# The long convolution's activations stored by channel, and its products widened to 96 or 128 columns

### What is the reference?

```python
x = x + attn_a(_layernorm(x))       # token mix, two projections, a scan, a projection
x = x + ffn(_layernorm(x))          # one of 8 matrices for each position
x = x + attn_b(_layernorm(x))       # below
x = x + ffn(_layernorm(x))

def attn_b(x, A_re, A_im, log_dt, C_re, C_im, D, W_out, b_out, gamma, beta):
    ...                                             # K: 256 taps for each of 128 channels
    Kf = jnp.fft.rfft(K, n=2 * L, axis=-1)
    uf = jnp.fft.rfft(x, n=2 * L, axis=1)
    y = jnp.fft.irfft(uf * Kf.T[None], n=2 * L, axis=1)[:, :L]   # causal convolution, L = 256
    y = y + x * D
    y = jax.nn.gelu(y)
    y = y @ W_out + b_out
    y = y[..., :H] * jax.nn.sigmoid(y[..., H:])
    ...                                             # layer norm of y
```

### Which lines change?

The float16 activations get another order in the same storage: channel outermost, then half, part and sequence, so that the 64 values of a channel are contiguous. A product reads 128 contiguous columns (the channel and the next) or 96, in place of 64, 32, 32 and 16; columns that belong to the next channel or to nothing are not read from PSUM. The 64 values behind the last channel are set to zero. A channel takes 128 PSUM columns in place of 64, so a half of a group takes two banks, and the ring has four places in place of eight; the sum of hi and lo is done in two instructions, one for each half of the sequence.

```diff
-        bank = [ctx.enter_context(nc.psum_tensor(f"bank{i}", [P, 512], F32)) for i in range(8)]
+        banks = ctx.enter_context(nc.psum_tensor("bank", [P, 8 * 512], F32))
+        bank = [banks[:, 512 * i:512 * (i + 1)] for i in range(8)]
...
-        u_both = u_space[:, 0:S * B].bitcast(F16).rearrange("p (c b f d) -> p c b f d", c=2, b=B, f=HALVES)
-        u_hi, u_lo = (u_both[:, k, :, :, :] for k in range(2))
+        u_flat = u_space.bitcast(F16)
+        u_hi, u_lo = (u_flat[:, 0:2 * S * B].rearrange("p (d f c b) -> p c b f d", c=2, b=B, f=HALVES)[:, k] for k in range(2))
...
+            link(nc.vector.memset(u_flat[:, 2 * S * B:2 * S * B + 4 * B], 0.0))
...
                 if n >= 4:
                     dve.wait_ge(s["gelu_done"], n - 3)
-                parts = bank[n % 8][:, :].rearrange("p (h c x) -> p x h c", h=HALF, c=2)
-                nc.vector.tensor_reduce(conv_sum[:, n % 4, :, :], parts, AXX, ALU.add).then_inc(s["summed"], 1)
+                parts = banks[:, 1024 * (n % 4):1024 * (n % 4 + 1)].rearrange("p (h r f c b) -> p f b h c r", h=HALF, r=2, f=HALVES, c=2)[..., 0]
+                for f in range(HALVES):
+                    i = nc.vector.tensor_reduce(conv_sum[:, n % 4, f * B:(f + 1) * B, :], parts[:, f], AXX, ALU.add)
+                i.then_inc(s["summed"], 1)
...
-                    if n >= 8:
-                        pe.wait_ge(s["summed"], n - 7)
+                    if n >= 4:
+                        pe.wait_ge(s["summed"], n - 3)
                     for j in range(HALF):
                         jj = HALF * part + j
                         far, near = toep[g % TSLOTS][:, 0:P, jj, :], toep[g % TSLOTS][:, P:S, jj, :]
-                        o = bank[n % 8][:, j * 4 * B:(j + 1) * 4 * B].rearrange("p (c f b) -> p c f b", c=2, f=HALVES)
-                        u = u_both[:, :, :, :, GROUP * g + jj].rearrange("p c b f -> p c f b")
-                        mm(o, near[:, :, 0], u, start=True, stop=False)
-                        mm(o[:, 0, :, :], near[:, :, 1], u[:, 0, :, :], start=False, stop=False)
-                        mm(o[:, :, 1, :], far[:, :, 0], u[:, :, 0, :], start=False, stop=False)
-                        i = mm(o[:, 0, 1, :], far[:, :, 1], u[:, 0, 0, :], start=False, stop=True)
+                        o = banks[:, 1024 * (n % 4) + j * 8 * B:1024 * (n % 4) + (j + 1) * 8 * B]
+                        ch = 4 * B * (GROUP * g + jj)
+                        wide, u = (u_flat[:, ch:ch + k * B] for k in (8, 6))
+                        mm(o, near[:, :, 0], wide, start=True, stop=False)
+                        mm(o[:, 0:6 * B], near[:, :, 1], u, start=False, stop=False)
+                        mm(o[:, 2 * B:8 * B], far[:, :, 0], u, start=False, stop=False)
+                        i = mm(o[:, 2 * B:8 * B], far[:, :, 1], u, start=False, stop=True)
                     i.then_inc(s["conv_half"], 1)
```

### What did one profiled run look like?

The page is one execution under the profiler, slowest core; times in us unless marked ns, Lnnn a source line. Parts: engine busy times, 40 slices in busy tenths (PEclk is TensorE's granted clock), DMA queues, the critical chain, the costliest instruction groups (busy, mean ns, idle before and its releaser), DMA issues.

```text
span 328.7 us, 4355 instructions
## 1 busy us (share of the span) xinstructions
PE 177.7 (54%) x1336; PEld 134.1 (41%) x1336; DVE 217.6 (66%) x721; ACT 146.5 (45%) x351; POOL 123.2 (37%) x132
## 2 busy tenths in 40 slices
PE   0431234845648759997000049999999026696400
PEld 0420012421324427996000049999787012275300
DVE  0588999999999879653467873233077889923133
ACT  2624244483557855422093952221343367874100
POOL 6033244976815633202107330000078626643220
PEclk9999999975555989789655555555599657579955
DMA  7910111100000000318997978500000000024985
GB/s 141 296 28 0 46 51 57 40 1 0 2 1 0 0 1 6 89 39 205 404 406 281 425 325 309 205 2 1 2 1 0 0 1 0 0 66 120 290 232 173
DMA packets 30870, 34.87 MB, mean 106 GB/s; under 512 B 3945, under 2 KB 28657, under 8 KB 29825
## 3 DMA queue, kind: packets, MB, share of 16 engines
q1 hardware_dynamic: 28752, 30.22, 27.8%
q0 software_dynamic: 1376, 4.26, 4.3%
q10 hardware_dynamic: 720, 0.13, 0.2%
HBM read 24.78 MB, written 8.32 MB: 101 GB/s over the span
## 4 chain that ended last, share of the span: by engine, by line
DVE 35%; PE 32%; DMA 13%; ACT 11%; issue 6%; POOL 1%; SPq 1%; DVEq 0%; POOLq 0%; ACTq 0%
DVE stat L710 6%; DMA y_dram<-y_quad 6%; PE bank L1107 5%; PE bank L1013 5%; PE bank L1132 5%; DMA z<-y_dram,slot_i 3%; DVE X L936 3%; PE bank L1041 3%; ACT xn L371 3%; ACT shared L371 3%; DVE mv L713 3%; PE bank L1108 2%; PE bank L1109 2%; DVE nmr L724 2%; DVE shared L774 2%
## 5 line engine op out<-in xcount | busy, mean ns | idle before, releaser
L1107 PE MATMUL bank<-x_sorted,toep 128*128 128x64 f16 x96 | 26.5, 289 | 39.5 <-DVE x_sorted L902 39.5
L999 PE MATMUL bank<-perm,shared 128*128 128x368 f16 x128 | 34.7, 433 | 24.2 <-POOL shared L585 22.2
L999 PEld LDWEIGHTS bank<-perm,shared 128*128 128x128 f16 x128 | 15.3, 125 | 46.4 <-issue 41.0
L365 ACT ACTIVATE rstd<-mv,col 128x4 f32<-128x4 f32 x40 | 11.7, 292 | 49.8 <-DVE mv L713 49.7
L371 ACT ACTIVATE shared<-X,nmr,rstd 128x128 f32<-128x128 f32 x64 | 26.3, 480 | 13.7 <-DVE nmr L724 12.5
L585 POOL TENSOR_TENSOR shared<-shared 128x512 f16<-128x512 f32 x16 | 19.5, 1217 | 33.6 <-ACT shared L394 32.5
L1107 PEld LDWEIGHTS bank<-x_sorted,toep 128*128 128x128 f16 x96 | 14.9, 155 | 39.7 <-DVE x_sorted L902 39.7
L710 DVE BATCH_NORM_STATS2 stat<-X 128x6 f32<-128x128 f32 x128 | 27.8, 279 | 0.8
L983 PE MATMUL bank<-ow_pair,shared 128*128 128x256 f32 x32 | 13.7, 570 | 26.6 <-DVE shared L774 26.6
L1013 PE MATMUL bank<-w_sorted,x_sorted 128*128 128x128 f32 x184 | 26.3, 305 | 1.4 <-DVE x_sorted L792 1.4
L626 POOL TENSOR_TENSOR z<-z,mv 128x512 f32<-128x512 f32 x8 | 8.3, 1042 | 48.5 <-DVE mv L713 48.5
(11 more groups left out here) (200 smaller groups left out, 564.9 us busy)
## 6 DMA issues: line engine op xcount, KB each, us to landing
toep<-tap_dram SPq DMA_DIRECT2D x6, 2048.0 KB, 10.5
y_dram<-y_quad SPq DMA_DIRECT2D x20, 256.0 KB, 2.8
shared<-tap_dram SPq DMA_DIRECT2D x2, 2048.0 KB, 18.8
X<-in_L_attn_a_x SPq DMA_DIRECT2D x8, 256.0 KB, 5.5
out_y<-X SPq DMA_DIRECT2D x8, 256.0 KB, 2.8
w_sorted<-wT SPq DMA_DIRECT2D x23, 64.0 KB, 1.8
y_dram<-y_quad SPq DMA_DIRECT2D x4, 192.0 KB, 3.6
shared<-in_L_ffn_W SPq DMA_DIRECT2D x1, 512.0 KB, 6.2
```

The lines of the kernel that those rows point to most:

```text
L999: i = mm(permute_bank(n, e)[:, 0:SLOTS], v[:, n % 2, e * HALVES + f, :], perm[:, f, :], start=(k == 0), stop=(k == 3))
L1107: mm(o, near[:, :, 0], u, start=True, stop=False)
```

### How long did it take before?

| what | us |
|---|---|
| median of the timed runs | 329.71 |
| time of the profiled execution | 330.44 |
| its span in the trace | 328.7 |
| convolution, first product (chain of waits) | 193.19 |
| last sum of hi and lo, start and length | 229.45, 0.70 |
| last gelu, start and length | 230.17, 0.42 |
| first transpose after it | 230.64 |
| TensorE busy in the span | 177.7 |
| VectorE busy in the span | 217.6 |
| one sum of hi and lo (x16) | 0.692 |
| one gelu (x16) | 0.424 |

### Faster or slower?

| what | before | after |
|---|---|---|
| median of the timed runs, us | 329.77 (4 runs) | 337.17 (4 runs) |
| profiled span, us | 328.7 | 335.0 |
| first product of the convolution, us | 193.19 | 204.73 |
| from it to the start of the last sum, us | 36.26 | 33.78 |
| from the first transpose behind it to the end of the last `W_out` product, us | 24.04 | 21.09 |

A forecast was written before the change was run, and what follows sets the result against it. TensorE was taken to bound the convolution, running gapless at half clock. A gain of 9 us there and about 3.5 us behind it, with 0.2 us possibly added by the last sums, gave 329.7 - 12.5, about 317 us; range 312 to 330.

The forecast's parts named there:

- the denser convolution brings the clock up about 5.5 us in: Convolution: 16 channels in 5.5 us, then 112 at raised clock in 19.5 us; 25 us in place of 34, gain 9.
- The strongest way to the other side: Convolution: clock stays at 0.50, each channel costs 0.35 in place of 0.26 us, 11 us more, 340 us; slower had chance 0.18.
- 0.17 us for a channel at 2.4 GHz: Convolution: a channel's 416 columns take 0.17 us at 2.4 GHz, if the weight loads stay hidden.
- fallback: Convolution: weight loads not hidden behind the products, 0.03 us each; gain shrinks to about 6 us, 323 us; no own chance.
- The reading of the 0.26 us before: Convolution before: 0.10 us for the 64-column product, 0.16 for three others; 144 columns would need only 0.12 us.
- 3.5 us behind the convolution: Behind the convolution: first W_out group, 3.41 against 1.73 us, transposes and bias products at full clock save about 3.5 us.
- The second sum's cost: VectorE: two smaller sums should fit into the 1.4 us of half a group; the last ones may add 0.2 us.

### Why was the prediction wrong?

The forecast was 317 us, faster; the kernel took 337.17 us against 329.77, slower by 2.2% (1.8 to 2.6%).

**The main cause was left out of the sum: the stores into the new layout.** The prediction priced the products, the clock and what follows the convolution, and put the instructions that fill the buffer at nothing; the diff changes only their view and not their lines. With the channel outermost, each 2-byte value lands 128 bytes behind the last, and a store of 512 values went from 0.63 to 2.49 us on ScalarE and from 0.69 to 2.44 us on VectorE. Eight of each are 15 and 13 us of extra work, on two engines that overlap but for the last chunk. They stand on the path to the first product, which came at 204.73 instead of 193.19 us: 11.5 us lost. With the old order of the stores put back under the same wide products, the first product came at 194.73 us and the kernel took 325.7 us; with the new layout kept but neighbouring values written one after the other, the stores took 1.10 and 1.05 us and the kernel 326.7 us. Both are faster than before. On ScalarE a value costs 4.9 ns with a step of 128 bytes and 1.2 ns without; with a step of 132 bytes it costs 4.8 ns, so it is not a matter of a power of two. The Trainium skill, "SBUF — State Buffer", the note on cachelines, says that an access which moves on to another 16-byte line pays a penalty. The trace agrees that scattered writes pay; no run here shows the 16 bytes.

**The step "the denser convolution brings the clock up about 5.5 us in" held.** The convolution started at 204.73 us; the granted clock averages 0.55 from 205 to 210 us and is 1.00 from there on. With the products narrow, and the rest as after the change but for one bank in place of two for half of a group, it stayed at 0.50 through the whole stage though TensorE was as gapless; it rose only with the wide products. The strongest way to the other side, a clock that stays down, was therefore not what happened; that its 340 us lies close to the measured time is chance.

**The step "0.17 us for a channel at 2.4 GHz" failed.** It came out at 0.25 us, 63 ns for a product on average, so the convolution gained 2.5 us and not 9. The prediction made it conditional on hidden weight loads. Its fallback priced each unhidden load at 0.03 us and the time at 323 us, which does not add up: the 448 products of 112 channels would cost 13 us more, the whole gain. The traces show about 0.02 us a product, 0.08 us a channel. What bound was the reading of the taps: their 128 values in a partition stand 64 bytes apart. Reading 128 contiguous values instead brought a channel to 0.18 us, the convolution from 33.8 to 26.0 us, and the kernel to 329.1 us. With narrow products at half clock a channel took 0.25 us too, so the pace did not follow TensorE's clock; that the taps set it there as well was not tried. A limit other than the columns could have been suspected beforehand, since products of 32 and 16 columns took nearly the same time, 0.16 us for three, where 80 columns at half clock ask for 0.07. The Trainium skill, "TensorE: Matmul & The Clock Gate", section "Back-to-back issue gap", says that the spacing of pairs of load and product is set by both of them; the trace agrees, as the same products passed at 63 or 46 ns by how their taps were read. Its sustained 81 ns for 128 columns is more than the mean distance behind a 128-column product at full clock here, 76 ns with stepped and 55 ns with contiguous taps. The measurements decide.

**The reading of the 0.26 us before was incomplete.** The prediction left half of it, and 2 of the stage's 36 us, unexplained. In the trace before, about a quarter of the channels took 0.33 us and the others 0.27. With contiguous columns but unchanged widths all took about 0.25 us, and the stage fell from 36.3 to 31.9 us. So the gain inside the stage is that of contiguity. Widening took 1.9 us of it back, most of it before the clock rose, when the first 14 channels took about 0.35 us each, as 416 columns ask at half clock.

**The step "3.5 us behind the convolution" was nearly right in size**: from the first transpose to the last `W_out` product 21.1 us in place of 24.0, a gain of 3.0. The second sum's cost, given as 0.2 us, was under 0.1 (0.77 against 0.70 us at the end), and the sums never held TensorE up.

The parts of the measured time add up: 11.5 later to start, 2.5 won in the convolution, 3.0 behind it, 0.1 lost at the last sum, make 6.1 us of the 6.3 us between the two spans.

### What carries over to other kernels?

A new layout is paid where it is written: price the instructions that fill the buffer, also where the diff shows them only as another view, and let neighbours in memory follow one another in the instruction's order. Before widening or warming up products, ask what sets their pace now; if 16 and 32 columns take the same time, it is not the columns. Look at how the stationary operand is read: here 416 columns at full clock took the 0.25 us that 144 took at half clock, and fell to 0.18 us only with contiguous taps. A raised clock still pays in the next stage, here about 3 us.

### What did the runs show of the hardware?

- ScalarE and VectorE pay nearly alike for scattered 2-byte writes, 4.7 to 4.9 ns a value for steps of 128 or 132 bytes, and 2.2 and 2.0 ns a value once two neighbours follow each other and pairs stand 64 bytes apart, although the float32 source is then read with a step.
- With a stationary 128x128 float16 operand read with a step of 64 bytes, products followed at one in about 62 ns on average, 144 columns for four at a granted clock of 0.50 as well as 416 at 1.00; without a step, at 1.00, 128 and 96 columns follow at 0.18 us for four, near the 0.17 us that their 416 columns need at 2.4 GHz.
- Gapless products of 64, 32, 32 and 16 columns (144 in 0.25 us) left the clock at 0.50 for 32 us; products of 128 and 96 columns brought it to 1.00 within 3.4 to 5.3 us of their start in the five kernels that had them.
